# Regrouped cross-attention keys and another order of the last self-attention heads in a decoder layer

### What is the reference?

```python
x = x + attn(layernorm(x))          # 8 heads of 16, causal, geometric bias in the scores, softmax, @ w_out
x = x + xattn(layernorm(x), ctx)    # one head of width 128 over 1601 keys:
    # q = query @ Wq + bq; k = ctx @ Wk + bk; v = ctx @ Wv + bv; softmax(q k^T) v
x = x + ffn(layernorm(x))           # sigmoid gate, top 2 of 8 experts + a shared one,
    # hidden 512, exact gelu; the sum is divided by its largest magnitude per token
```

### What does the change do?

The odd heads' scores go to other banks of the same four, so that bank 7 (the residual x1) and bank 4 (its turned, centred form x1cT) come free earlier than bank 5, where the heads' sum stands. The x1 product now stands between the turns of heads 5 and 6, x1cT's between those of 6 and 7, and the even heads' sum is made in one piece behind the last turn. The product of wv and `centre` moves behind the bias product of the first keys. The raw product signals before its one-column bias product, which gets a bank of its own.

The cross keys are grouped 512 and 1089: the first shift is from the first step's maximum alone and is made by GpSimd; the second shift is from all three maxima, and the second and third exponentials wait for it. The sum over the first 512 keys is issued ahead of the last turns, in place of a `fill`.

```diff
+        def score_bank(h):
+            return 4 + (h // 2 + 2) % 4 if h % 2 else h // 2
         def score(h):
-            return bank(h // 2 + 4 * (h % 2))[:, 0:T]
+            return bank(score_bank(h))[:, 0:T]
...
-        wv_bank = bank(4)[:, W:2 * W]
+        wv_bank = bank(6)[:, T:T + W]
-        raw_bank, row_bank = bank(6)[:, 0:P + 1], bank(5)[:, 0:P]
+        raw_bank, row_bank, bias_bank = bank(6)[:, 0:P], bank(5)[:, 0:P], bank(5)[:, P:P + 1]
...
             rstd_of(2)                                            # GpSimd
+            pool.wait_ge(bias_ready, 1)
+            pool.wait_ge(max0_ready, 1)
+            g.tensor_scalar(shift[:, 0:1], nmax2[:, 0:1], q_bias[:, 0:1], q_bias[:, 0:1], ALU.subtract, ALU.add
+                            ).then_inc(early_ready, 1)
             rstd_of(3)
...
             turn_head(4)                                          # TensorE
-            mm(wv_bank, cf("wvT2"), centre[:], start=True, stop=True)
             turn_head(5)
             pe.wait_ge(x0_ready, 2)
+            mm(x1_bank, ident[:], x0[:], start=True, stop=False)
+            turn_head(6)
             mm(x1cT_bank, x0[:, 1:V], ident[:], start=True, stop=False)
-            turn_head(6)
-            for n in range(2):
-                pe.wait_ge(probsT_ready[n], 1)
-            sum_heads(range(GROUPS), (0,))
+            pe.wait_ge(probsT_ready[0], 1)
             turn_head(7)
-            sum_heads(range(GROUPS), (1,))
+            pe.wait_ge(probsT_ready[1], 1)
+            sum_heads(range(GROUPS))
             pe.wait_ge(rden_ready, 1)
             tr(rden_bank, rden_wide[:], ident[:]).then_inc(rden_turned, 1)
-            mm(x1_bank, ident[:], x0[:], start=True, stop=False)
...
             step(0, bq2, True)
+            mm(wv_bank, cf("wvT2"), centre[:], start=True, stop=True)
             pe.wait_ge(x1cT_ready, 1)
-            mm(raw_bank[:, 0:P], w2[:, 0:P], x1cT[:], start=True, stop=True)
-            mm(raw_bank[:, P:P + 1], x1cT[:], w2[:, P:P + 1], start=True, stop=True).then_inc(raw_filled, 1)
+            mm(raw_bank, w2[:, 0:P], x1cT[:], start=True, stop=True).then_inc(raw_filled, 1)
+            mm(bias_bank, x1cT[:], w2[:, P:P + 1], start=True, stop=True)
...
             pe.wait_ge(cprobs_ready, 2)
             turn_run(1)
-            fill(FILL_COPY, 6, 256, start=False)
+            sum_run(0, early_bank, (0, 1), (2, 3)).then_inc(mixed_filled, 1)
             pe.wait_ge(cprobs_ready, 3)
             turn_run(2)
             turn_run(3)
-            sum_run(0, early_bank, (0, 1), ())
-            sum_run(1, early_bank, (), (6, 7)).then_inc(mixed_filled, 1)
+            sum_run(1, late_bank, (4, 5), ())
             pe.wait_ge(crden_ready, 1)
...
-            act.wait_ge(x1cT_ready, 1)                            # ScalarE
-            copy(wv2[:], wv_bank).then_inc(wv_ready, 1)
             act.wait_ge(raw_filled, 1)
             copy(raw[:], raw_bank).then_inc(raw_ready, 1)
+            copy(wv2[:], wv_bank).then_inc(wv_ready, 1)
...
             exp_keys(0, cprobs[:, 0:2 * T], even[:, T:3 * T], 0)
-            exp_keys(1, cprobs[:, 2 * T:4 * T], even[:, 5 * T:7 * T], 0)
-            act.wait_ge(low_ready, 1)
-            exp_keys(2, cprobs[:, EARLY:NK], late_scores, 1)
+            act.wait_ge(late_ready, 1)
+            exp_keys(1, cprobs[:, 2 * T:4 * T], even[:, 5 * T:7 * T], 1)
+            exp_keys(2, cprobs[:, SECOND:NK], late_scores, 1)
...
-            step_max(0, even[:, T:3 * T])                         # VectorE
-            link(step_max(1, even[:, 5 * T:7 * T]))
-            link(d.scalar_tensor_tensor(out=low[:, 0:1], in0=nmax2[:, 0:1], scalar=nmax2[:, 1:2], in1=q_bk,
-                                        op0=ALU.min, op1=ALU.subtract))
-            d.tensor_tensor(shift[:, 0:1], low[:, 0:1], q_bk, ALU.add).then_inc(early_ready, 1)
+            step_max(0, even[:, T:3 * T]).then_inc(max0_ready, 1)
+            step_max(1, even[:, 5 * T:7 * T])
             link(step_max(2, late_scores))
-            link(d.scalar_tensor_tensor(out=low[:, 1:2], in0=nmax2[:, 2:3], scalar=q_bk, in1=low[:, 0:1],
-                                        op0=ALU.subtract, op1=ALU.min))
-            d.tensor_tensor(shift[:, 1:2], low[:, 1:2], q_bk, ALU.add).then_inc(low_ready, 1)
+            dve.wait_ge(max0_ready, 1)
+            link(d.scalar_tensor_tensor(out=low[:, 0:1], in0=nmax2[:, 0:1], scalar=nmax2[:, 1:2], in1=nmax2[:, 2:3],
+                                        op0=ALU.min, op1=ALU.min))
+            d.tensor_scalar(shift[:, 1:2], low[:, 0:1], q_bias[:, 0:1], q_bias[:, 0:1], ALU.subtract, ALU.add
+                            ).then_inc(late_ready, 1)
```

More of the change, by code:

```diff
@@ L31 @@
 ORDER = (0, 2, 4, 6, 1, 3, 5, 7)
-EARLY = 1024
+SECOND = 1024
 STEPS = [((0, 256, 0, 0), (256, 512, 0, 1)),
-         ((512, 768, 256, 2), (768, EARLY, 256, 3)),
-         ((EARLY, 1313, 512, 4), (1313, NK, 512, 5))]
+         ((512, 768, 256, 2), (768, SECOND, 256, 3)),
+         ((SECOND, 1313, 512, 4), (1313, NK, 512, 5))]
 HALF = [[(lo, hi) for lo, hi, _, _ in parts] for parts in zip(*STEPS)]
@@ L146, in decoder_half @@
         x1cT = sb("x1cT", [P, P])
-        raw, qx, q_bias = sb("raw", [P, P + 1]), sb("qx", [P, P]), sb("q_bias", [P, 1])
-        nmax2, low, shift = sb("nmax2", [P, 3]), sb("low", [P, 2]), sb("shift", [P, 2])
+        raw, qx, q_bias = sb("raw", [P, P]), sb("qx", [P, P]), sb("q_bias", [P, 1])
+        nmax2, low, shift = sb("nmax2", [P, 3]), sb("low", [P, 1]), sb("shift", [P, 2])
         cprobs, cprobsT = sb("cprobs", [P, NK]), sb("cprobsT", [P, KT, P])
@@ L190, in decoder_half @@
         rstd_turned = sem("rstd_turned")
-        cscore_filled, early_ready, low_ready = sem("cscore_filled"), sem("early_ready"), sem("low_ready")
+        cscore_filled, early_ready, late_ready = sem("cscore_filled"), sem("early_ready"), sem("late_ready")
+        max0_ready = sem("max0_ready")
         cprobs_ready, cprobs_turned = sem("cprobs_ready"), sem("cprobs_turned")
@@ L225, in decoder_half @@
         late_width = STEPS[2][0][1] - STEPS[2][0][0]
-        late_scores = odd[:, BANK - late_width:BANK - late_width + NK - EARLY]
+        late_scores = odd[:, BANK - late_width:BANK - late_width + NK - SECOND]
         def tile_rows(j):
@@ L456, in _ @@
             pe.wait_ge(wv_ready, 1)
+            pe.wait_ge(bias_ready, 1)
             step(2, bq2, True)
@@ L505, in _ @@
             last.then_inc(crden_turned, 1)
-            sum_run(2, late_bank, (8, 9), ())
+            sum_run(2, late_bank, (), ())
             sum_run(3, late_bank, (), (KT - 2, KT - 1)).then_inc(mixed_filled, 1)
@@ L692, in max_pair @@
                 dve.wait_ge(score_filled, n + 2)
-                d.tensor_reduce(nmax[:, h:h + 3:2], banks(n, T), X, ALU.max, negate=True).then_inc(max_ready, 2)
+                d.tensor_reduce(nmax[:, h:h + 3:2], banks(score_bank(h), T), X, ALU.max, negate=True).then_inc(max_ready, 2)
             def keep_heads(n, heads, turned):
@@ L719, in _ @@
             dve.wait_ge(roots_turned, 1)
-            d.tensor_tensor(qx[:], raw[:, 0:P], row_bank, ALU.mult).then_inc(qx_ready, 1)
+            d.tensor_tensor(qx[:], raw[:], row_bank, ALU.mult).then_inc(qx_ready, 1)
             dve.wait_ge(rstd_ready, 3)
             dve.wait_ge(w2_ready, 1)
-            d.scalar_tensor_tensor(out=q_bias[:], in0=raw[:, P:P + 1], scalar=rstd[:, 2:3], in1=bq2[:, P:P + 1],
+            d.scalar_tensor_tensor(out=q_bias[:], in0=bias_bank, scalar=rstd[:, 2:3], in1=bq2[:, P:P + 1],
                                    op0=ALU.mult, op1=ALU.add).then_inc(bias_ready, 1)
@@ L729, in step_max @@
                 return d.tensor_reduce(nmax2[:, n:n + 1], scores, X, ALU.max, negate=True)
-            q_bk = q_bias[:]
-            step_max(0, even[:, T:3 * T])
-            link(step_max(1, even[:, 5 * T:7 * T]))
-            link(d.scalar_tensor_tensor(out=low[:, 0:1], in0=nmax2[:, 0:1], scalar=nmax2[:, 1:2], in1=q_bk,
-                                        op0=ALU.min, op1=ALU.subtract))
-            d.tensor_tensor(shift[:, 0:1], low[:, 0:1], q_bk, ALU.add).then_inc(early_ready, 1)
-            link(step_max(2, late_scores))
-            link(d.scalar_tensor_tensor(out=low[:, 1:2], in0=nmax2[:, 2:3], scalar=q_bk, in1=low[:, 0:1],
-                                        op0=ALU.subtract, op1=ALU.min))
-            d.tensor_tensor(shift[:, 1:2], low[:, 1:2], q_bk, ALU.add).then_inc(low_ready, 1)
+            step_max(0, even[:, T:3 * T]).then_inc(max0_ready, 1)
+            step_max(1, even[:, 5 * T:7 * T])
+            link(step_max(2, late_scores))
+            dve.wait_ge(max0_ready, 1)
[3 more added lines that the diff above has]
+                            ).then_inc(late_ready, 1)
             def keep_run(n):
@@ L752, in _ @@
             dve.wait_ge(cprobs_ready, 3)
-            link(d.scalar_tensor_tensor(out=total[:, 0:1], in0=cden[:, 0:1], scalar=cden[:, 1:2], in1=rescale[:],
```

(3 more changed lines are left out.)

### What does the profiler show before the change?

One profiled execution on the slowest core, in us unless ns is written; L12 is line 12 of the kernel. 1 busy time (PEld: TensorE's weight loads), 2 busy tenths in 40 slices (PEclk: granted clock), 3 DMA queues, 4 the chain that ended last, 5 costly groups with the idle time before them and its releaser, 6 DMA issues.

```text
span 47.7 us, 1069 instructions; the slowest of 8 cores (47.3 to 47.7 us)
## 1 busy us (share of the span) xinstructions
PE 43.2 (91%) x388; PEld 37.2 (78%) x388; DVE 25.6 (54%) x84; ACT 26.2 (55%) x89; POOL 7.0 (15%) x25
## 2 busy tenths in 40 slices
PE   1999999999999996999999999999999999999400
PEld 1989988559946665868886789999999999999200
DVE  1008525499870223696971412892688995277430
ACT  0935426499958142019764941399999947620000
POOL 5652860000000040000000031019200000000000
PEclk9999999999999999999999999999999999999999
DMA  0370799999999998999979200000000000000001
GB/s 0 93 237 2 179 333 367 271 208 309 289 320 309 333 330 289 320 361 368 277 223 273 72 4 0 7 0 0 0 0 0 0 0 0 14 0 0 0 0 55
DMA packets 1733, 6.96 MB, mean 146 GB/s; under 512 B 320, under 2 KB 832, under 8 KB 1344
## 3 DMA queue, kind: packets, MB, share of 16 engines
q1 hardware_dynamic: 1440, 6.43, 43.9%
q10 hardware_dynamic: 288, 0.46, 3.3%
HBM read 6.83 MB, written 0.07 MB: 145 GB/s over the span
## 4 chain that ended last, share of the span: by engine, by line
PE 90%; DVE 3%; issue 1%; ACT 1%
PE even L522 18%; PE odd L535 17%; PE odd L320 8%; PE even L430 5%; PE even L379 4%; PE even L477 4%; PE odd L391 3%; PE even L469 3%; PE odd L430 2%; PE odd L483 2%; PE even L329 2%; PE odd L469 2%; PE even L361 1%; PE odd L361 1%; PE odd L323 1%; PE odd L335 1%
## 5 line engine op out<-in xcount | busy, mean ns | idle before, releaser
L535 PE MATMUL odd<-expert_in,hid 128*128 128x128 f32 x72 | 9.0, 275 | 0.0
L535 PEld LDWEIGHTS odd<-expert_in,hid 128*128 128x128 f32 x72 | 8.5, 192 | 0.0
L651 ACT ACTIVATE hid<-even,ffn_in 128x128 f32<-128x128 f32 x24 | 6.5, 368 | 1.3 <-PE even L522 1.3
L522 PE MATMUL even<-x3T,expert_in 128*128 128x128 f32 x48 | 6.4, 277 | 0.0
L320 PE MATMUL odd<-zeros 128*128 128x128 bf16 x41 | 5.1, 286 | 1.0 <-DVE zeros L666 1.0
L522 PEld LDWEIGHTS even<-x3T,expert_in 128*128 128x128 f32 x48 | 5.8, 192 | 0.0
L275 POOL TENSOR_TENSOR rstd<-var_eps,minus_half 128x1 f32<-128x1 f32 x4 | 2.2, 550 | 21.9 <-ACT squares L566 20.7
L320 PEld LDWEIGHTS odd<-zeros 128*128 128x128 bf16 x41 | 4.2, 134 | 1.2 <-DVE zeros L666 1.0
L651 ACT ACTIVATE hid<-pre,ffn_in 128x128 f32<-128x128 f32 x12 | 3.6, 388 | 0.8 <-DVE pre L772 0.8
L808 DVE SCALAR_TENSOR_TENSOR acc<-odd,mix,acc 128x128 f32<-128x128 f32 x8 | 2.8, 351 | 2.0 <-PE odd L535 1.9
L522 PE MATMUL even<-x3cT,expert_in 128*128 128x128 f32 x24 | 3.0, 278 | 0.0
(11 more groups left out here) (194 smaller groups left out, 79.8 us busy)
## 6 DMA issues: line engine op xcount, KB each, us to landing
expert_in<-expert_w SPq DMA_DIRECT2D x3, 1536.0 KB, 14.9
down_b_in<-down_b SPq DMA_DIRECT2D x1, 576.0 KB, 21.2
crows<-ctx_rows SPq DMA_DIRECT2D x1, 416.0 KB, 5.6
cT<-ctxT SPq DMA_DIRECT2D x1, 400.5 KB, 4.6
cross_in<-cross_pack ACTq DMA_DIRECT2D x1, 257.5 KB, 4.0
key_in<-key_pack ACTq DMA_DIRECT2D x1, 194.0 KB, 3.0
x_in<-x_pack SPq DMA_DIRECT2D x1, 128.0 KB, 2.8
wv_in<-w_v SPq DMA_DIRECT2D x1, 64.0 KB, 2.8
```

The lines of the kernel that those rows point to most:

```text
L522: last = mm(up_bank[e % 4][:, i * P:(i + 1) * P], up_in(e, i), x3cT[:] if e < UNSCALED else x3T[:], start=True, stop=True)
L535: last = mm(b, hid[:, e % 4, i, :], down_in(e, i), start=(i == 0), stop=(e < E and i == IT - 1))
L651: a.activation(hid[:, e % 4, i, :], pre[:, e, i, :] if e < UNSCALED else up_bank[e % 4][:, i * P:(i + 1) * P], ACT.Gelu, bias=ff("up_b")[: ...
```

### What were the times without the change?

| what | value |
|---|---|
| time, median of 3 | 49.57 us (49.45 to 49.61) |
| profiled execution, its own time | 49.47 us |
| its span (first to last instruction) | 47.7 us |
| granted TensorE clock, mean of each core | 0.991 to 1.000 |
| TensorE / VectorE / ScalarE / GpSimd busy | 91% / 54% / 55% / 15% |
| TensorE in the chain that ended last | 90% |
| copy of x1cT ends; bias product of the first keys ends and the raw product begins, in the chain | 17.12; 17.43 us |
| first cross exponential begins, after the first shift | 21.24 us |
| product sums of early keys, of late keys, begin | 24.16, 25.55 us |
| first product of the experts | 27.77 us |

### What was predicted before the run?

It took a nearly unbroken TensorE chain from the last self-attention heads to the second residual, then TensorE-bound experts, as the bound. -0.40 + 0.10 - 0.20 = -0.50 us, less a little for hand-overs, gave 49.15 us, between 48.85 and 49.55.

### What happened to the run time?

The kernel needs nearly the same time, 0.46% more.

The changed kernel takes 49.77 us (median of 6 runs, 49.63 to 49.91) against 49.53 us before (6 runs, 49.24 to 49.61). The ratio is 1.0046 with a 95% interval of 1.0026 to 1.0067: slower by 0.24 us, between 0.13 and 0.33. The forecast was 49.15 us, faster.

The account below looks back on a forecast made before the run.

Parts of the forecast that it names:

- -0.40 (heads): Self-attention heads: with only the x0 product ahead, last turns start near 13.3 instead of 13.67; projection gains about 0.40 us.
- 0.10 (wv product): Between first keys' bias product and raw product: costs its 0.22 us, raw's earlier semaphore returns some 0.12; net +0.10.
- 0.20 (cross softmax): Cross softmax: early sums leave the stretch behind the last turns; 0.34 slack, less slip and copies, leaves about 0.20 gain.
- The slip of the second exponential: Cross softmax: second exponential needs the third step's maximum, about 22.05 against 21.92; late exponentials slip by 0.1 to 0.15.
- The early sum on TensorE: Cross softmax on TensorE: half of the 1.09 us of early sums leaves the stretch behind the last turns.
- The slack of 0.34 us in front of the reciprocals' turns: Cross softmax: reciprocals ready at 24.84, their turns began at 25.18; this 0.34 caps the early sum's gain.
- The first exponential's early start: Cross softmax: the first exponential's early start is worth nothing by itself.
- a slower case, 49.8 us: Late shift and reciprocals slip 0.5 us or more, last head's turns gain only 0.15; slower by over 0.3% given 0.09.

### Why was the prediction wrong?

The forecast was 49.15 us, between 48.85 and 49.55; the kernel took 49.77. The forecast was a sum of -0.40 (heads) + 0.10 (wv product) - 0.20 (cross softmax) = -0.50 us, with a little taken off. In lengths behind the first score product, the change measured -0.24, +0.16 and +0.26, together +0.19 us by the two totals (19.49 to 19.68; the parts are rounded); the time rose by 0.24 us (interval 0.13 to 0.33).

**The main cause.** The second of the three cross exponentials used to run directly behind the first on ScalarE, 2.45 us behind the first maximum. With its keys in the second group it waits for the maximum over the third step's scores, which TensorE has filled only at 20.94 us, then for that maximum (0.77), the minimum of three (0.23) and the shift (0.28): it starts at 22.32, which is 2.69 us behind the first maximum. (VectorE itself is busy with the first two maxima until 20.92, so earlier scores alone would not have helped.) The experts and all behind them hang on it. With the cross softmax put back as it was and everything else of the change kept, this length fell to 2.45 again and the kernel took 49.43 us; with the new cross softmax as the only change to the kernel before, it was 2.69 and the kernel took 49.75 us. With that one wait taken away, by using the first shift for the second exponential and summing its tiles in the early bank, it took 49.38 us.

**The slip of the second exponential: right in sign, too small.** The forecast said 0.1 to 0.15 us; it is 0.24. In the kernel before, the second shift was finished 2.86 us behind the first maximum (22.17 + 0.16, maximum at 19.47) and wasn't needed before 3.11 (22.58), when the third exponential ran. The change makes it ready 0.20 earlier, at 2.66, but needs it 0.66 earlier, at 2.45. I counted the two small operations with 0.45 us from the end of the maximum to the exponential, which is what the two took before the change (21.88 to 22.33); by the chain they now take 0.59 with their hand-overs (21.73 to 22.32). Of the 0.14 between, 0.11 is in the second operation: a tensor_scalar of 0.27 us now makes the shift, where a tensor_tensor of 0.16 us did. So nearly half of the 0.24 is the price of another instruction and not of the new grouping as such; no run has the grouping with the old instruction.

**The early sum on TensorE: the step that failed.** I expected that moving half of the 1.09 us of sums ahead of the last turns would take it off the path, so that the cross softmax as a whole would gain 0.20 us; it lost 0.26. The moved sum stands behind the turns of the second exponential's tiles, and from those on TensorE had no gap worth the name, before or after the change: before it, TensorE ended these turns at 23.40, and the third exponential, whose tiles come next, was read out at 23.41. A piece that only moves inside such a run brings nothing: last turns started 0.88 us behind the third exponential's start before (22.58 to 23.46) and 1.32 behind it after (23.00 to 24.32). The slack of 0.34 us in front of the reciprocals' turns was not slack of the path either, since TensorE was busy until they began. From the second exponential to the experts the kernel took 5.85 us before and 5.87 after; with the sum put back behind the last turns and the 0.11 us of zeros back in front of them, 5.85. Two small terms are in this besides the place: the change left out zeros of 0.11 us, and the sum cut in two takes more in the chain (1.02 us in one piece before, 0.59 twice after). The place that looks better is TensorE's 0.37 us wait before those turns, but VectorE's copy of the tiles to be summed ended at 23.40 (22.71 + 0.69), when the wait was over at 23.15.

**The first exponential's early start: right that it is worth nothing by itself.** It came 0.48 us earlier (1.77 to 1.29 us behind the first maximum), because its shift needs the first maximum alone and GpSimd makes it while VectorE goes on, and ScalarE then waited 0.62 us.

**The wv product between the bias product and the raw product: right place, price a little low.** The forecast was +0.22 for the product and -0.12 for the earlier signal of the raw product, net +0.10; the stretch from the projection to the first product with `qx` grew by 0.16. With the product moved into the wait for the turned row, the stretch fell from 2.72 to 2.49 us and the kernel took 49.46 us, so the product costs its full length. The earlier signal gave 0.07 and not 0.12: ScalarE's copy of raw did start 0.11 sooner, beside the product's 0.22, but the turned row of roots, behind the one-column product on TensorE, now ended at 18.37, hardly before that copy (18.39). VectorE's queue took up the row's signal and started the operation at 18.46, 0.07 behind the copy, where it was 0.03 before; the chain goes through the row.

**The heads' order: right in sign, too large by 0.16 us.** The forecast had the turns of the last head about 0.37 sooner and the projection 0.40. The turns came 0.31 sooner, and the odd heads' sum ended 0.35 sooner (7.24 to 6.89 us behind the first scores). The projection gained only 0.24, because the bias product in front of it reads `bq2`, which ScalarE copies after its copy of the turned reciprocals. That copy started only 0.12 us sooner (6.65 to 6.53) and ended at 15.31, so TensorE, released from the sum at 15.40, started the bias product at 15.46, where before the one followed the other without a gap. The profile names no releaser for these 0.06 us, and the product itself takes 0.07 more in the chain behind the gap (0.63 to 0.70); that the copy is behind both is inferred from the order of the waits, not from a run. I had followed TensorE's queue and not ScalarE's. The pieces of the heads' new order were not run apart.

The sum of the three misses, 0.16 + 0.06 + 0.46, is 0.68 us, which is the distance from -0.50 to +0.19 within rounding.

The forecast also had a slower case, 49.8 us, and it had the right wait in it: the second exponential no longer back to back with the first. That its time is near the measured one is luck, since it asked for the late shift and the reciprocals to slip by 0.5 us or more and for the last head's turns to gain only 0.15; behind the first maximum, the second exponential and the reciprocals slipped by 0.24, and the turns gained 0.31.

### What carries over to other kernels?

When a group is regrouped so that a chain's first member starts sooner, look at the member that sets the length of what follows and ask what it now waits for: the first exponential gained 0.48 us and the second, on which everything hung, lost 0.24. Work moved forward in an in-order queue helps only if it lands in a gap of that queue, and its input is there by then; inside an unbroken run, a sum moved forward together with 0.11 us of zeros left out changed the stretch by 0.02 us here. Move fillers last: a product of 0.22 us that was free between two waits costs all of its 0.22 us between two products that don't wait.

The share of busy time would not have found this: TensorE, the busiest engine, fell from 91% to 89% while the time rose, in part because two products of zeros were left out. The Trainium skill, "Perfetto Trace Analysis", section "Identifying the Most-Contended Engine", has the engine of highest occupancy optimized first, and judges TensorE's headroom by its useful work and its weight loads rather than its busy share. TensorE is that engine in this trace too (its weight loads fill 78% of the span before, 76% after), but the loss came through ScalarE's wait, at 54% busy.

### What did the runs show of the hardware?

VectorE's tensor_scalar with two per-partition operands on one column took 0.27 us, where the tensor_tensor that it replaced took 0.16 us (both `shift`). On GpSimd, whose records are rough, the same kind of tensor_scalar took 0.38 us and began some 0.20 us behind the maximum it waited for (two maxima take 1.29 us from 19.63, one 0.69, so the first ended near 20.32; GpSimd began at 20.51), where ScalarE follows VectorE within 0.03 us. The Trainium skill, "GPSIMD Engine Reference", section "Performance versus the Vector engine", has GpSimd at about twice VectorE's time for an addition over 2048 elements; for this one column the ratio is 0.38 to 0.27, or 1.4, and the later start adds more than that difference.

The lengths of the stages agree to about 0.02 us over nearly all cores, while the cores' spans differ by up to 0.8 us. Lengths taken behind the first score product resolved parts of 0.1 us that the median times of some ten runs leave inside their intervals.
